# Cross-attention on one core: four score banks, paired head groups, the last key projected once, keys in one bank

**Trace summary.** The page is one execution under the profiler, slowest core; times in us unless marked ns, Lnnn a source line. Parts: engine busy times, 40 slices in busy tenths (PEclk is TensorE's granted clock), DMA queues, the critical chain, the costliest instruction groups (busy, mean ns, idle before and its releaser), DMA issues. The chain is left out here.

```text
span 2079.6 us, 46343 instructions
## 1 busy us (share of the span) xinstructions
PE 1892.4 (91%) x12828; PEld 1661.9 (80%) x12829; DVE 1104.2 (53%) x3355; ACT 909.7 (44%) x2260; POOL 838.1 (40%) x1151
## 2 busy tenths in 40 slices
PE   6799999999999999999878995299999999999980
PEld 4799999999999999999645653288888888888870
DVE  6465556665566555666347887533333333333334
ACT  2466655566666665556344443222222222222220
POOL 1355555555555555555223555344043043031406
PEclk9999999999999999999778986599999999999995
DMA  6311111111111111111100011322020220201205
GB/s 188 83 48 47 41 47 51 47 47 41 47 47 47 41 47 47 51 45 49 61 1 13 28 40 49 119 94 88 28 88 28 88 88 28 88 26 49 86 26 157
DMA packets 91393, 121.33 MB, mean 58 GB/s; under 512 B 8944, under 2 KB 80800, under 8 KB 91232
## 3 DMA queue, kind: packets, MB, share of 16 engines
q1 hardware_dynamic: 78112, 78.45, 12.9%
q0 software_dynamic: 12672, 41.95, 5.9%
q10 hardware_dynamic: 576, 0.52, 0.1%
HBM read 88.24 MB, written 32.66 MB: 58 GB/s over the span
## 5 line engine op out<-in xcount | busy, mean ns | idle before, releaser
L375 POOL TENSOR_TENSOR ctxT_lo<-ctxT_all,ctxT_hi 128x516 fp32r<-128x516 f32 x128 | 166.3, 1299 | 445.5 <-ACT ctxT_hi L519 445.5
L535 ACT ACTIVATE pr<-sc,nmax 128x257 f32<-128x257 f32 x512 | 256.9, 503 | 85.2 <-DVE nmax L600 79.7
L483 PE MATMUL ppv<-rows 128*128 128x64 f32 x2048 | 244.2, 273 | 0.8 <-ACT rows L557 0.8
L483 PEld LDWEIGHTS ppv<-rows 128*128 128x128 f32 x2048 | 241.2, 193 | 1.2 <-ACT rows L557 1.0
L88 PE MATMUL p<-w_hi,xT_hi 128*128 x568 | 235.3, 414 | 1.3 <-DVE xT_lo L1458 1.3
L88 PE MATMUL p<-w_hi,xT_lo 128*128 x568 | 224.2, 395 | 0.0
L88 PE MATMUL p<-w_lo,xT_hi 128*128 x568 | 223.1, 393 | 0.0
L600 DVE CUSTOM_DVE_ANT_0 sc<-psc,negbias_all 128x257 f32<-128x257 f32 x512 | 204.4, 425 | 23.7 <-PE psc L456 2.5
L1474 DVE TENSOR_TENSOR h<-g,p 128x512 f32<-128x512 f32 x142 | 97.7, 688 | 213.5 <-PE p L88 213.5
L525 ACT CAST kT_hi<-pkv 128x258 fp32r<-128x258 f32 x256 | 92.9, 363 | 248.5 <-PE pkv L88 248.5
L575 DVE TENSOR_TENSOR kT_lo<-pkv,kT_hi 128x258 fp32r<-128x258 f32 x256 | 109.0, 426 | 153.1 <-ACT kT_hi L525 152.6
(11 more groups left out here) (200 smaller groups left out, 4814.9 us busy)
## 6 DMA issues: line engine op xcount, KB each, us to landing
ctxT_all<-in_ctxT SPq DMA_DIRECT2D x128, 257.0 KB, 2.8
rows<-in_w POOLq DMA_DIRECT2D x24, 1024.0 KB, 8.0
ys_scratch<-zero_rows SPq DMA_DIRECT2D x32, 288.0 KB, 3.2
xt<-xs_scratch SPq DMA_DIRECT2D x71, 128.0 KB, 2.0
ys_scratch<-ysb SPq DMA_DIRECT2D x71, 128.0 KB, 1.7
attn_all<-vlast_scratch SPq DMA_DIRECT2D x4, 1024.0 KB, 14.3
out_x<-x_all SPq DMA_DIRECT2D x8, 512.0 KB, 3.1
x_all<-in_x SPq DMA_DIRECT2D x1, 3072.0 KB, 14.7
```

The source lines that it names most:

```text
L375: pool.tensor_tensor(ctxT[1][:, k % 2], raw[:, k % RING], ctxT[0][:, k % 2].bitcast(F32), ALU.subtract).then_inc(s_cl, 1)
L483: mm = pe.matmul(ppv[:, GD * g:GD * (g + 1)], prT[:, c, g, :], v[:, k % 2, c, GD * g:GD * (g + 1)], start=(c == 0), stop=(c == SC - 1))
L535: act.activation(pr[:, k % 2, g, :], sc[:, k % 2, g, :], ACT.Exp, bias=nmax[:, k % 2, g:g + 1], scale=-1.0, accum_out=rsum[:, k % 2, g:g + ...
```

**Timings so far.**

- median of three runs: 2085.97 us (2085.1 to 2086.38)
- span of the profiled execution: 2079.6 us
- TensorE matmul busy, whole span: 1892.4 us (91%)
- VectorE / ScalarE / GpSimd busy: 1104.2 / 909.7 / 838.1 us
- from 110 to 950 us: TensorE busy: 840.00 of 840 us, granted clock 1.00
- the same stretch: VectorE / ScalarE / GpSimd busy: 503.65 / 506.71 / 427.24 us
- the same context cast (L519) of two batches in a row: starts at 601.19 and 608.51 us: 7.32 us apart

**Task.**

```python
x = x + _L0_xattn_ref(_layernorm(x, axis=-1), ctx_1024, wq, wk, wv, wo, rel_bias)   # x (128, 32, 256), ctx (128, 257, 256)
x = x + _L0_attn_ref(_layernorm(x, axis=-1), ...)
x = x + _L0_ffn_ref(_layernorm(x, axis=-1), ...)

def _L0_xattn_ref(query_states, key_value_states, wq, wk, wv, wo, rel_bias):
    q = shape(query_states @ wq, T)          # 16 heads of 16
    k = shape(key_value_states @ wk, S)
    v = shape(key_value_states @ wv, S)
    scores = jnp.einsum('bhtd,bhsd->bhts', q, k) + bias
    weights = jax.nn.softmax(scores, axis=-1)
    attn = jnp.einsum('bhts,bhsd->bhtd', weights, v)
    ...
    return attn @ wo
```

**Change tried.** The fourth group of scores gets a PSUM bank of its own, so that all four groups are scored at once, as two pairs on the two halves of the array's rows. For that the weighted values share a bank with the first transposed probabilities, so the transposes wait for the addition of the batch before. The 257th key is projected once for all batches and copied into place by GpSimd in each batch; the other 256 keys, two halves, lie in one bank, and are cast and subtracted in one instruction each. Values have a bank of their own. ScalarE's step is now: four exponentials, key cast, context cast, values. GpSimd's step keeps its order.

```diff
+            for half in range(CH):
+                for c in range(CH):
+                    mm = pe.matmul(pkl[:, B * half:B * (half + 1)], m["wk"][:, c, P * half:P * (half + 1)],
+                                   ctxlast[:, c, :], start=(c == 0), stop=(c == CH - 1))
+            mm.then_inc(s_klmm, 1)
...
-        ctxT = split("ctxT", [P, 2, CH, SP2])
+        ctxT = split("ctxT", [P, 2, CH, SK])
         zeros = sb("zero_rows", [P, D])
         qf = sb("qbd_f32", [P, CH, HPG, T])
         qbd = split("qbd", [P, 2, CH, HPG, T])
-        kT = split("kT", [P, 2, CH, SP2])
+        kT_parts = sb("kT", [P, 2, 2, CH, SP2], F32R)
+        kT = [kT_parts[:, part] for part in range(2)]
 
         v = m["w3"][:, 0:2 * SC * D].rearrange("p (u c d) -> p u c d", u=2, c=SC)
-        sc = sb("sc", [P, 2, GROUPS, S])
+        sc = m["spare"][:, 0:2 * GROUPS * S].rearrange("p (u g s) -> p u g s", u=2, g=GROUPS)
...
-        pkv = [bank("pkv0"), bank("pkv1")]
-        psc = [bank("psc0"), bank("psc1"), bank("psc2")]
+        pk, pv = bank("pk"), bank("pv")
+        psc = [bank(f"psc{g}") for g in range(GROUPS)]
         ppt = [bank("ppt0"), bank("ppt1")]
-        ppv = bank("ppv")
+        ppv = ppt[0]
...
+                pool.tensor_copy(kT_parts[:, :, k % 2, :, S - 1], m["klast"][:, :, :, bass.ds(n, 1)].squeeze(3)).then_inc(s_klast, 1)
...
-            def keys(j, k, half):
+            def keys(j, k):
 
                 n = RING * j + k
-                if half == 0:
-                    pe.wait_ge(s_cl, n + 1)
-                after(pe, s_kk[1] if half == 0 else s_vk, n)
-                for ch in range(CH):
-                    mm = exact3(pe, pkv[(k + half) % 2][:, 0:SP2], [w[:, ch, P * half:P * (half + 1)] for w in wk],
-                                [c[:, k % 2, ch, :] for c in ctxT], ch == 0, ch == CH - 1)
-                mm.then_inc(s_kmm[half], 1)
+                pe.wait_ge(s_cl, n + 1)
+                after(pe, s_kk, n)
+                for half in range(CH):
+                    for ch in range(CH):
+                        mm = exact3(pe, pk[:, SK * half:SK * (half + 1)], [w[:, ch, P * half:P * (half + 1)] for w in wk],
+                                    [c[:, k % 2, ch, :] for c in ctxT], ch == 0, ch == CH - 1)
+                mm.then_inc(s_kmm, 1)
 
             def values(j, k):
                 n = RING * j + k
-                pe.wait_ge(s_kk[0], n + 1)
+                after(pe, s_vk, n)
                 for c in range(SC):
                     for ch in range(CH):
-                        mm = exact3(pe, pkv[k % 2][:, D * c:D * (c + 1)], [x[:, k % 2, ch, P * c:P * (c + 1)] for x in ctxT],
+                        mm = exact3(pe, pv[:, D * c:D * (c + 1)], [x[:, k % 2, ch, P * c:P * (c + 1)] for x in ctxT],
                                     [w[:, ch, :] for w in wv], ch == 0, ch == CH - 1)
                 mm.then_inc(s_vmm, 1)
 
-            def scores(j, k, groups):
+            def scores(j, k):
 
 
                 n = RING * j + k
-                if groups[0] == 0:
-                    pe.wait_ge(s_qbd, n + 1)
-                    for half in range(CH):
-                        pe.wait_ge(s_kk[half], n + 1)
-                    after(pe, s_biased, GROUPS * n)
-                if groups[0] == GROUPS - 1:
-                    pe.wait_ge(s_biased, GROUPS * n + 1)
-                for side_by_side in (groups[0:2], groups[2:]):
+                pe.wait_ge(s_qbd, n + 1)
+                pe.wait_ge(s_klast, n + 1)
+                pe.wait_ge(s_kk, n + 1)
+                after(pe, s_biased, GROUPS * n)
+                for pair in range(GROUPS // 2):
                     for i, (a, b) in enumerate(EXACT):
-                        for g in side_by_side:
+                        for g in (2 * pair, 2 * pair + 1):
                             r = GD * (g % 2)
-                            mm = pe.matmul(psc[g % 3][:, 0:SP2],
+                            mm = pe.matmul(psc[g][:, 0:SP2],
                                            qbd[a][r:r + GD, k % 2, g // 2, :, :].rearrange("p h t -> p (h t)"),
                                            kT[b][r:r + GD, k % 2, g // 2, :], start=(i == 0), stop=(i == len(EXACT) - 1))
                             if i == len(EXACT) - 1:
@@ -464,6 +473,8 @@
                 n = RING * j + k
                 for c in range(SC):
                     after(pe, s_ptk[c], n)
+                    if c == 0:
+                        after(pe, s_added, n)
...
-                after(pe, s_added, n)
...
-                    scores(j, k, range(GROUPS - 1))
+                    scores(j, k)
                     if more:
-                        keys(j, k + 1, 0)
+                        keys(j, k + 1)
                     if not (isinstance(j, int) and j == 0 and k == 0):
                         weigh(j - 1 if k == 0 else j, (k - 1) % RING)
-                    scores(j, k, range(GROUPS - 1, GROUPS))
                     if more:
-                        keys(j, k + 1, 1)
                         values(j, k + 1)
                     turn(j, k)
...
-            def high_k(n, k, half):
-                act.wait_ge(s_kmm[half], n + 1)
-                if half == 0:
-                    after(act, s_scmm, GROUPS * (n - 1))
-                act.copy(kT[0][:, k % 2, half, :], pkv[(k + half) % 2][:, 0:SP2]).then_inc(s_kh[half], 1)
+            def high_k(n, k):
+                act.wait_ge(s_kmm, n + 1)
+                after(act, s_scmm, GROUPS * (n - 1))
+                act.copy(kT[0][:, k % 2, :, 0:SK], pk[:].rearrange("p (h s) -> p h s", h=CH)).then_inc(s_kh, 1)
 
             def keep_v(n, k):
                 act.wait_ge(s_vmm, n + 1)
                 after(act, s_pv, n - 1)
-                act.copy(v[:, k % 2, :, :].rearrange("p c d -> p (c d)"), pkv[k % 2][:, 0:SC * D]).then_inc(s_vk, 1)
+                act.copy(v[:, k % 2, :, :].rearrange("p c d -> p (c d)"), pv[:, 0:SC * D]).then_inc(s_vk, 1)
...
-                    if not (last and k >= RING - 2):
-                        high_ctx(j, k + 2)
                     after(act, s_ptmm[1], n - 1)
                     after(act, s_last, n - 1)
                     after(act, s_rinv, n - 1)
-                    exps(n, k, range(GROUPS - 1))
+                    exps(n, k, range(GROUPS))
                     if more:
-                        high_k(n + 1, k + 1, 0)
-                        high_k(n + 1, k + 1, 1)
-                    exps(n, k, range(GROUPS - 1, GROUPS))
+                        high_k(n + 1, k + 1)
+                    if not (last and k >= RING - 2):
+                        high_ctx(j, k + 2)
                     if more:
                         keep_v(n + 1, k + 1)
...
-            def low_k(n, k, half):
-                dve.wait_ge(s_kh[half], n + 1)
-                dve.tensor_tensor(kT[1][:, k % 2, half, :], pkv[(k + half) % 2][:, 0:SP2],
-                                  kT[0][:, k % 2, half, :].bitcast(F32), ALU.subtract).then_inc(s_kk[half], 1)
+            def low_k(n, k):
+                dve.wait_ge(s_kh, n + 1)
+                dve.tensor_tensor(kT[1][:, k % 2, :, 0:SK], pk[:].rearrange("p (h s) -> p h s", h=CH),
+                                  kT[0][:, k % 2, :, 0:SK].bitcast(F32), ALU.subtract).then_inc(s_kk, 1)
...
-                    biased(n, k, range(GROUPS - 1))
+                    biased(n, k, range(GROUPS))
                     if more:
-                        low_k(n + 1, k + 1, 0)
+                        low_k(n + 1, k + 1)
                     if not (isinstance(j, int) and j == 0 and k == 0):
                         keep_attn(n - 1, k - 1)
-                    biased(n, k, range(GROUPS - 1, GROUPS))
-                    if more:
-                        low_k(n + 1, k + 1, 1)
                     dve.wait_ge(s_exp, GROUPS * (n + 1))
```

More of the change, by code:

```diff
@@ L38 @@
 SP2 = S + S % 2
+SK = SC * P
 GT = 4
@@ L92, in load_context @@
 def load_context(eng, d, m, n, k):
-    eng.dma_start(m["ctxT"][:, k, :, 0:S],
-                  d["ctxT"].rearrange("(c p) b s -> p c b s", p=P)[:, :, bass.ds(n, 1), :]).then_inc(m["s_ctx"][k], 16)
+    eng.dma_start(m["ctxT"][:, k, :, :],
+                  d["ctxT"].rearrange("(c p) b s -> p c b s", p=P)[:, :, bass.ds(n, 1), 0:SK]).then_inc(m["s_ctx"][k], 16)
 def load_expert(eng, d, m, e):
@@ L141, in project_queries @@
         pvl = ctx.enter_context(nc.psum_tensor("pvl", [B, 512], F32))
+        pkl = ctx.enter_context(nc.psum_tensor("pkl", [P, 512], F32))
         s_x = [sem("x_loaded_first"), sem("x_loaded_second"), sem("x_loaded_rest")]
@@ L147, in project_queries @@
         s_stats, s_mv, s_ve, s_rstd, s_xn = sem("q_stats"), sem("q_mv"), sem("q_ve"), sem("q_rstd"), sem("q_xn")
-        s_wh, s_w, s_pad = sem("wq_high"), sem("wq_split"), sem("padding_zeroed")
+        s_wh, s_w = sem("wq_high"), sem("wq_split")
+        s_klmm, s_klh, s_klk = sem("klast_mm"), sem("klast_high"), sem("klast_split")
```

(29 more changed lines are left out.)

**Effect.** Run time went up by 8.7%.

The changed kernel takes 2266.79 us (2263.23 to 2268.15) against 2085.97 us: the ratio is 1.0871, 95% interval 1.0853 to 1.0888. It is slower by 181 us.

A forecast was written before the change was run, and what follows sets the result against it. The prediction took a chain from ScalarE's late context cast through GpSimd's weighing and next query to bound attention: next scores near 8.6 us, period up about 1.3 us, times 127 batches +165 us, from 2086 to 2250 us (2205 to 2285).

The forecast's parts named there:

- TensorE's own work falls to about 6.67 us a batch: Steady attention: fourth head group's scores no longer stand alone, saving 0.55 us and about 0.1 us of switch back, from 7.32.
- The late cast holds up GpSimd's low part: Attention: context cast behind four exponentials and key cast, ending at 4.3 us; the weighing, needed by the addition, at 5.7.
- The query of the next batch, later in GpSimd's order, sets the next scores at 8.6 us: Attention: from weighing at 5.7 us, 2.65 to the query's low part, about 0.25 more; next scores near 8.6.
- the branch over the addition ends at 8.2: Attention's other branch: weighing, addition, transposes, ending near 8.2 us after the scores start, before the query's branch.
- the first exponential: ScalarE in attention: starts about 1.15 us after the scores, against 1.39 before, when a VectorE copy held it up.
- the copy of the last key and the signal: End of GpSimd's chain in attention: about 0.25 us added after the query's low part.
- The sum is 127 periods of 1.3 us, 165 us: Whole attention: period grows by about 1.3 us, times 127 batches +165 us, from 2086 to 2250.
- TensorE's wait of up to 1.8 us a batch: TensorE in attention: forecast to get about 2 us of idle time a batch.
- The way to the other side: Attention: GpSimd's chain overlaps the next batch more, TensorE's work sets the period, 0.65 us saved times 127, about 2003; faster 0.06.

**Why the prediction was right, and where it was off.**

The changed kernel takes 2266.79 us, 8.7% more than the 2085.97 us before (1.0853 to 1.0888), because ScalarE now casts context n+2 behind four exponentials and the key cast, 3.85 us after the scores begin and not 0.19. With the cast alone put back in front, and the rest of the change kept, the kernel took 2017.87 us (0.9696 of the kernel before, 0.9676 to 0.9716). With the cast alone moved back in the kernel before, behind three exponentials, it took 2243.28 us beside 2081.75. The cause is settled from both sides.

The prediction was slower by 8%, 2250 us (2205 to 2285). Its steps:

- **TensorE's own work falls to about 6.67 us a batch, from 7.32, as the fourth score group joins a pair.** Right. With the cast in front the interval was 6.82 us, of which TensorE still waited about 0.11 for the addition; so its own work is about 6.7 us, an estimate. In the changed kernel itself this gain lies off the path. The page "TensorEngine Tiling (Array Packing)" of the Trainium skill says (Key Properties) that different tiles can execute their weight loads and matmuls in parallel; the trace agrees: in the kernel before, the six half-height matmuls of a pair of groups take 0.46 us and the three of the single group behind it 0.45, and in the changed kernel the twelve of two pairs take 0.93.
- **The late cast holds up GpSimd's low part, behind it the weighing of the last key, and so the addition.** Right. The cast began 3.85 us after the scores, the weighing 5.89, the addition 6.43; forecast were 3.7 and 5.7 for the first two. TensorE waited 1.76 us for the addition ahead of the transposes.
- **The query of the next batch, later in GpSimd's order, sets the next scores at 8.6 us, and the branch over the addition ends at 8.2.** Right in the path and the period: in the batch shown it was 8.67 us, 8.63 on the mean of ordinary ones, and the scores began 0.13 to 0.14 us after the query's low part ended in 93 of 94 ordinary batches, which is the plain hand-over. The branch over the addition was sized too short by about 0.4 us: it ends only about 0.04 us ahead of the query's. From the start of the weighing to the start of the transposes it took 1.71 us, of which 0.30 are the weighing, 0.92 the addition and 0.5 the two hand-overs, and then, where nothing else held the scores (cast in front), 1.03 us to them. That the period came so close is in part luck, since two errors cancel. The chain up to the weighing took 5.89 us and not 5.7, as the first exponential began 1.39 us after the scores and not 1.15; that is for the most part not VectorE's copy of the transposed probabilities, for with the weighing moved ahead of the low part that copy ended 0.8 us ahead of the scores and the first exponential still began at 1.32. And 0.25 us were put on for the copy of the last key and the signal, where only the 0.14 of the hand-over came on top: the copy took 0.19 us on GpSimd but filled a wait of 0.18 us that was there anyway. With GpSimd's weighing ahead of the low part, TensorE waited for the query alone, and the time fell only to 2217.35 us, as the weighing had left the query's branch too and the batch became 0.25 us shorter.
- **The sum is 127 periods of 1.3 us, 165 us.** Measured were 181. The two traces are 184 us apart; of these the longer period of the ordinary batches gives 165, as forecast. Nearly all of the rest, about 17 us, is the granted clock: TensorE's wait of up to 1.8 us a batch was forecast, at about 2, but not priced. After the first two, 19 of 124 batches took over 9.3 us instead of 8.6; in all 19 the granted clock was 0.82 or 0.83 on the mean, and in one of them that was read matmul by matmul those of 256 columns started 0.21 us apart instead of 0.12, which is 1.2 GHz against 2.4. With the wait filled with matmuls that nothing reads, the clock stayed at 1.00 and the kernel took 2251.15 us, 15.6 us less (about 13 by the ratios to the kernel before). The page "TensorE: Matmul & The Clock Gate" of the Trainium skill (What's actually happening) says that "the default state is throttled, and activity releases the throttle"; the filled kernel agrees with it. What is left is small: 4 us in the first two batches, less 6 at the end of the attention, and 4.3 us in the pooling stage, which the change does not touch and where the granted clock was 0.74 against 0.75. No run here looked into those.
- **The way to the other side, TensorE's own work setting the period and 2003 us.** It did not happen in this kernel. The cast in front comes near it, with 2017.87 us; there the period was 6.82 us, and the addition, behind the exponentials and the key cast, still held the transposes back by about 0.11.

**What to carry to other kernels.**

When an instruction moves within one engine's order, follow what its result releases on every other in-order engine, until the chain closes on the engine that was full: here a cast with slack of its own stood ahead of GpSimd's work that the addition needed, and 3.7 us of delay became 1.3 us a batch. Look for a second branch before a cure, and see which one ends last: here the longest wait (1.76 us, for the addition) was not on the branch that ended the period. Reordering GpSimd behind the late cast gave 49 us, putting the cast back 249. A full TensorE in the profile does not rule out a wait of 0.1 us; the constant hand-over to it shows one. Where a full TensorE is going to wait in every batch, allow also for the granted clock.

**What the runs showed of the hardware.**

- With TensorE waiting 1.7 to 1.8 us in each batch of 8.6, the granted clock fell for a while in 19 of 124 batches, to 0.82 or 0.83 on the mean of the batch, and each took 0.75 to 1.14 us longer. With waits of up to 1.5 us in a batch of 8.37 us (weighing first), only one of the 124 was long (9.15 us, 0.82), and with waits of up to 1.1 us in 8.58 (the kernel before with the cast late), none. What makes the difference between them was not tried.
- A hand-over that binds has a constant length: TensorE's scores began 0.13 to 0.14 us after GpSimd's low part of the query ended (93 of 94 ordinary batches of the changed kernel), and its transposes 0.24 us after VectorE's addition ended (all 113 batches read with the cast in front).
- A small copy on GpSimd (128x4, 0.19 us), put into the 0.18 us that GpSimd waits for its own results, cost nothing: from the start of the weighing to the end of the query's low part it was 2.65 us before and 2.64 with it.
